# One loop over three feed-forward stages, with the squares and a multiply moved

### What does this kernel compute?

```python
def _qlora_linear(x, q, scale, bias, la, lb):
    w = _dequant(q, scale)                      # q / 7.5 - 1, times a scale per 16 columns
    base = jnp.einsum('btd,od->bto', x, w) + bias
    lora = jnp.einsum('btr,or->bto', jnp.einsum('btd,rd->btr', x, la), lb)
    return base + lora
...
h = x
for blk in range(3):
    i0, i1 = (2 * blk, 2 * blk + 1)
    y = _qlora_linear(h, qweights[i0], scales[i0], biases[i0], lora_a[i0], lora_b[i0])
    y = _layernorm(y, ln_gamma[blk], ln_beta[blk])
    y = jax.nn.gelu(y, approximate=False)
    y = _qlora_linear(y, qweights[i1], scales[i1], biases[i1], lora_a[i1], lora_b[i1])
    h = y + h
return h
```

### What was edited?

The three stages become one loop over 24 tiles `g`. Four things differ. The first projections of the next stage's tiles 0 to 2 are made in the last three tiles of a stage, as for any other tile. The squares for the statistics of the next tile are issued on ScalarE before the gelus of this tile and not after its second projection. The multiply of the even blocks of the apply pass moves from GpSimd to VectorE. The preparation of the weights `nx1` and of the LoRA weights comes after the tiles 4, 5 and 6 and not after 5, 6 and 7.

```diff
+    NG = 3 * NQ
+    def g_args(g):
+        s, qt = g // NQ, g % NQ
+        return 2 * s, 2 * s + 1, qt, slice(qt * 512, (qt + 1) * 512), g % 3, s
+
+    def y1_emit(g, l1v=None):
+        a, _, qt, qsl, slot, s = g_args(g)
+        return y_group(a, M.hT, h_qt_ready[qt], qsl, slot, l1v=l1v)
...
-    for s in range(3):
-        a, b = 2 * s, 2 * s + 1
...
-        y1q[0] = y_group(a, M.hT, h_qt_ready[0], slice(0, 512), 0)
-        y1q[1] = y_group(a, M.hT, h_qt_ready[1], slice(512, 1024), 1)
...
-        for qt in range(NQ):
+    y1q[0] = y1_emit(0)
+    y1q[1] = y1_emit(1)
...
+    for g in range(NG):
+        a, b, qt, qsl, slot, s = g_args(g)
...
+        sqvs_next = emit_sq(g + 1, (g + 1) // NQ) if g + 1 < NG else None
         for oc in range(NF):
...
-                eng1 = "gpsimd" if aslot == 0 else "vector"
...
-                g1 = p.add(eng1, lambda e, oc=oc, asl=asl, slot=slot, ab=ab:
-                           e.tensor_mul(asl, M.ySB[:, slot, oc, :], ab[:]),
-                           waits=pw, inc=("ge" if aslot == 0 else "ve"))
+            p.add("vector", lambda e, oc=oc, asl=asl, slot=slot, ab=ab:
+                  e.tensor_mul(asl, M.ySB[:, slot, oc, :], ab[:]),
+                  waits=pw, inc="ve")
...
-            if qt + 1 < NQ:
-                qmv = emit_stats_mm(qt + 1, emit_sq(qt + 1, s), s)
-                chain_emit(qt + 1, qmv)
+        if g + 1 < NG:
+            qmv = emit_stats_mm(g + 1, sqvs_next, (g + 1) // NQ)
+            chain_emit(g + 1, qmv)
...
-            if qt + 3 < NQ:
-                y1q[qt + 3] = y_group(a, M.hT, h_qt_ready[qt + 3],
-                                      slice((qt + 3) * 512, (qt + 4) * 512),
-                                      (qt + 3) % 3, l1v=l1v_next)
+        if g + 3 < NG:
+            y1q[g + 3] = y1_emit(g + 3, l1v=l1v_next)
...
-                elif qt == 5:
-                    y1_all = max(v for (_, v) in y1q.values())
+            elif qt == 4:
+                y1_all = max(y1q[gg][1] for gg in range(NQ * s, NQ * s + NQ))
                 lora_lastuse[0] = ("mm", y1_all)
                 prep_big(nx1, ("mm", y1_all), [0, 1, 2])
                 w_lora[nx0] = prep_lora(nx0, ("mm", y1_all))
-                elif qt == 6:
+            elif qt == 5:
                 prep_big(nx1, None, [3, 4, 5])
-                elif qt == 7:
+            elif qt == 6:
                 w_big[nx1] = prep_big(nx1, None, [6, 7])
```

More of the change, by code:

```diff
@@ L1211, in chain_emit @@
             bb[:], bb[:], ab[:]), inc="ve")
-    prev_y2_last = None
-    for s in range(3):
-        a, b = 2 * s, 2 * s + 1
-        if s > 0:
-            w_lora[b] = prep_lora(b, prev_y2_last)
-        y1q = {}
-        y1q[0] = y_group(a, M.hT, h_qt_ready[0], slice(0, 512), 0)
-        y1q[1] = y_group(a, M.hT, h_qt_ready[1], slice(512, 1024), 1)
[L1221 to L1224, removed]
+    NG = 3 * NQ
[5 more added lines that the diff above has]
+        return y_group(a, M.hT, h_qt_ready[qt], qsl, slot, l1v=l1v)
+    prev_y2_last = None
+    y1q = {}
+    y1q[0] = y1_emit(0)
+    y1q[1] = y1_emit(1)
+    l1v3 = y_lora(0, M.hT, h_qt_ready[2], slice(1024, 1536),
+                  extra=[("mm", y1q[1][1])])
+    y1q[2] = y1_emit(2, l1v=l1v3)
+    qmv = emit_stats_mm(0, emit_sq(0, 0), 0)
+    chain_emit(0, qmv)
+    sqx_last = None
+    for g in range(NG):
+        a, b, qt, qsl, slot, s = g_args(g)
+        cur_evs = y1q[g][0]
+        ab, bb = _ab(g)
+        if qt == 0 and s > 0:
+            w_lora[b] = prep_lora(b, prev_y2_last)
+        if g == 2 * NQ:
             for xs in (0, 1):
@@ L1227, in emit_f1 @@
                     "sync", _nop, waits=[sqx_last], inc=f"xf{xs}")
-        qmv = emit_stats_mm(0, emit_sq(0, s), s)
-        chain_emit(0, qmv)
-        for qt in range(NQ):
[L1231 to L1239, removed]
-                eng1 = "gpsimd" if aslot == 0 else "vector"
-                pw = [("ve", chain_bv[qt]), ("ae", cur_evs[oc])]
-                if p.applyscr_gate[aslot]:
-                    pw.append(p.applyscr_gate[aslot])
-                g1 = p.add(eng1, lambda e, oc=oc, asl=asl, slot=slot, ab=ab:
-                           e.tensor_mul(asl, M.ySB[:, slot, oc, :], ab[:]),
-                           waits=pw, inc=("ge" if aslot == 0 else "ve"))
[L1247 to L1259, removed]
-            if qt + 3 < NQ:
-                l1v_next = y_lora(a, M.hT, h_qt_ready[qt + 3],
-                                  slice((qt + 3) * 512, (qt + 4) * 512),
[L1263 to L1272, removed]
-            if qt + 1 < NQ:
-                qmv = emit_stats_mm(qt + 1, emit_sq(qt + 1, s), s)
-                chain_emit(qt + 1, qmv)
[L1276 to L1281, removed]
-                y1q[qt + 3] = y_group(a, M.hT, h_qt_ready[qt + 3],
-                                      slice((qt + 3) * 512, (qt + 4) * 512),
-                                      (qt + 3) % 3, l1v=l1v_next)
[L1285 to L1293, removed]
-                elif qt == 5:
-                    y1_all = max(v for (_, v) in y1q.values())
-                    lora_lastuse[0] = ("mm", y1_all)
-                    prep_big(nx1, ("mm", y1_all), [0, 1, 2])
-                    w_lora[nx0] = prep_lora(nx0, ("mm", y1_all))
-                elif qt == 6:
-                    prep_big(nx1, None, [3, 4, 5])
-                elif qt == 7:
-                    w_big[nx1] = prep_big(nx1, None, [6, 7])
@@ L1303, in emit_f1 @@
[L1303 to L1306, removed]
+        sqvs_next = emit_sq(g + 1, (g + 1) // NQ) if g + 1 < NG else None
+        gelu_vs = []
+        for oc in range(NF):
+            aslot = oc % 2
+            asl = M.apply_scr[:, aslot * 512:(aslot + 1) * 512]
+            ub = M.sqjunk[:, aslot * 512:(aslot + 1) * 512]
+            pw = [("ve", chain_bv[g]), ("ae", cur_evs[oc])]
+            if p.applyscr_gate[aslot]:
+                pw.append(p.applyscr_gate[aslot])
+            p.add("vector", lambda e, oc=oc, asl=asl, slot=slot, ab=ab:
+                  e.tensor_mul(asl, M.ySB[:, slot, oc, :], ab[:]),
+                  waits=pw, inc="ve")
+            v1 = p.add("vector", lambda e, asl=asl, ub=ub, bb=bb:
+                       e.tensor_add(ub, asl, bb[:]), inc="ve")
+            gv = p.add("scalar", lambda e, oc=oc, ub=ub, s=s: e.activation(
+                M.feat8[:, oc, :], ub, AF.Gelu,
+                bias=M.lbcol[:, s, oc:oc + 1], scale=M.lgcol[:, s, oc:oc + 1]),
+                waits=[("ve", v1), ("dc", p.dc)], inc="ae")
+            p.applyscr_gate[aslot] = ("ae", gv)
+            gelu_vs.append(gv)
@@ new lines, in emit_f1 @@
+        p.abc_gate[g % 2] = ("ae", max(gelu_vs))
+        p.ysb_gate[slot] = ("ae", max(gelu_vs))
+        g_ready = ("ae", max(gelu_vs))
+        l1v_next = None
+        if g + 3 < NG:
+            a3, _, qt3, qsl3, _, _ = g_args(g + 3)
+            l1v_next = y_lora(a3, M.hT, h_qt_ready[qt3], qsl3,
+                              extra=[("mm", y1q[g + 2][1])])
+        y2_evs, y2_last = y_group(b, M.feat8, g_ready, slice(0, 512), slot)
+        hv = 0
+        for oc in range(NF):
+            hv = p.add("vector", lambda e, oc=oc, qsl=qsl, slot=slot:
+                       e.tensor_add(M.hT[:, oc, qsl], M.hT[:, oc, qsl],
+                                    M.ySB[:, slot, oc, :]),
+                       waits=[("ae", y2_evs[oc])], inc="ve")
@@ new lines, in emit_f1 @@
+        h_qt_ready[qt] = ("ve", hv)
+        p.ysb_gate[slot] = ("ve", hv)
+        if g + 1 < NG:
+            qmv = emit_stats_mm(g + 1, sqvs_next, (g + 1) // NQ)
+            chain_emit(g + 1, qmv)
+            if g + 1 == 2 * NQ:
+                sqx_last = ("mm", qmv)
+        if s == 2:
+            emit_epilogue_qtile(p, M, io, qt,
+                                M.hT[:, :, qt * 512:(qt + 1) * 512],
+                                h_qt_ready[qt], "const",
+                                io.get("last", False))
@@ new lines, in emit_f1 @@
+        if g + 3 < NG:
+            y1q[g + 3] = y1_emit(g + 3, l1v=l1v_next)
+        if s < 2:
+            nx0, nx1 = 2 * s + 2, 2 * s + 3
+            g0 = None if s == 0 else prev_y2_last
+            if qt == 0:
+                prep_big(nx0, g0, [0, 1, 2])
+            elif qt == 1:
+                prep_big(nx0, None, [3, 4, 5])
+            elif qt == 2:
+                w_big[nx0] = prep_big(nx0, None, [6, 7])
+            elif qt == 4:
+                y1_all = max(y1q[gg][1] for gg in range(NQ * s, NQ * s + NQ))
+                lora_lastuse[0] = ("mm", y1_all)
+                prep_big(nx1, ("mm", y1_all), [0, 1, 2])
+                w_lora[nx0] = prep_lora(nx0, ("mm", y1_all))
+            elif qt == 5:
+                prep_big(nx1, None, [3, 4, 5])
+            elif qt == 6:
+                w_big[nx1] = prep_big(nx1, None, [6, 7])
@@ L1310, in _new_prog @@
+        if qt == NQ - 1:
+            y1_last = max(y1q[gg][1] for gg in range(NQ * s, NQ * s + NQ))
+            prev_y2_last = ("mm", y2_last)
```

(2 more changed lines are left out.)

### Where does the old version spend its time?

How to read it: one execution, slowest core, us unless ns; L and a number is a source line. 1 busy time by engine, 2 the same in 40 slices (tenths; PEclk the granted TensorE clock), 3 DMA queues, 4 the chain that set the end, 5 groups by cost and what they waited for, 6 DMA issues and landing times.

```text
span 8097.1 us, 56659 instructions; the slowest of 8 cores (8061.9 to 8097.1 us)
## 1 busy us (share of the span) xinstructions
PE 4778.3 (59%) x18281; PEld 1734.6 (21%) x18624; DVE 2844.0 (35%) x4889; ACT 3002.5 (37%) x4569; POOL 564.8 (7%) x660
## 2 busy tenths in 40 slices
PE   3555567776875233355456777787606656646553
PEld 1221122222221111122122222222202212212211
DVE  4433433222123666444343222212143332333444
ACT  1212344554563121122234555465412333332333
POOL 0000100000000000000000000000010111110000
PEclk8776788988987666677678888898857878878776
DMA  2011111101001122200211000100141111010111
GB/s 73 32 45 52 60 42 34 32 25 37 23 24 54 56 85 83 86 32 26 76 47 47 32 33 33 38 23 24 45 125 36 31 31 32 24 38 25 47 42 60
DMA packets 120315, 362.17 MB, mean 45 GB/s; under 512 B 24464, under 2 KB 24464, under 8 KB 120016
## 3 DMA queue, kind: packets, MB, share of 16 engines
q1 hardware_dynamic: 120016, 358.51, 13.9%
HBM read 291.07 MB, written 67.37 MB: 44 GB/s over the span
## 4 chain that ended last, share of the span: by engine, by line
PE 48%; DVE 21%; DMA 13%; ACT 9%; POOL 4%; issue 3%; SPq 2%; DVEq 0%; POOLq 0%; ACTq 0%
PE pf L790 8%; PE pf L1107 8%; PE pf L830 8%; PE pf L819 7%; ACT probs L800 4%; DMA xq<-xbuf 3%; PE pf L634 3%; PE pf L883 3%; PE pf L724 3%; PE pf L653 3%; PE pb L480 2%; DMA xbuf<-xq 2%; POOL probs L808 2%; DVE xq L570 2%; POOL apply_scr L1245 2%
## 5 line engine op out<-in xcount | busy, mean ns | idle before, releaser
L800 ACT ACTIVATE probs<-pf,negM_col 128x512 bf16<-128x512 f32 x2304 | 1582.9, 687 | 813.5 <-PE pf L790 759.8
L819 PE MATMUL pf<-probs,v_sb 128*128 128x512 bf16 x2286 | 902.6, 395 | 468.8 <-ACT probs L800 268.2
L480 PE MATMUL pb<-ident_bf,prep_bf 128*128 128x128 bf16 x1536 | 198.5, 310 | 1373.8 <-DVE prep_bf L336 461.5
L841 DVE RECIPROCAL rcp_row<-pf 1x512 f32<-1x512 f32 x128 | 428.2, 3345 | 1407.3 <-PE pf L830 1403.6
L830 PE MATMUL pf<-probs,ones_col 128*1 128x512 bf16 x2304 | 886.6, 385 | 8.3 <-ACT probs L800 3.7
L790 PE MATMUL pf<-qT,kT 128*128 128x512 bf16 x2178 | 849.9, 398 | 4.0 <-issue 4.0
L808 POOL TENSOR_SCALAR_AFFINE_SELECT probs<-probs 128x512 bf16<-128x512 bf16 x512 | 313.4, 612 | 5470.5 <-ACT probs L800 5470.5
L1119 ACT ACTIVATE ySB<-pf,bcol 128x512 bf16<-128x512 f32 x384 | 263.8, 687 | 760.1 <-PE pf L1111 757.4
L539 ACT ACTIVATE sq<-pb 128x1024 bf16<-128x1024 bf16 x128 | 130.9, 1023 | 915.3 <-DVE cols L533 915.3
L480 PEld LDWEIGHTS pb<-ident_bf,prep_bf 128*128 128x128 bf16 x1536 | 147.8, 140 | 1430.3 <-DVE prep_bf L336 423.5
L1107 PE MATMUL pf<-hT,wbuf 128*128 128x512 bf16 x1495 | 378.1, 395 | 80.0 <-ACT ySB L1119 45.5
(11 more groups left out here) (135 smaller groups left out, 5483.5 us busy)
## 6 DMA issues: line engine op xcount, KB each, us to landing
xq<-xbuf SPq DMA_DIRECT2D x128, 512.0 KB, 3.4
xbuf<-xq SPq DMA_DIRECT2D x96, 512.0 KB, 2.6
xq<-x SPq DMA_DIRECT2D x64, 512.0 KB, 3.5
rcp_bc<-rowrt SPq DMA_DIRECT2D x128, 256.0 KB, 3.3
xq4f<-xbuf SPq DMA_DIRECT2D x64, 512.0 KB, 4.5
wstage<-wqkvT SPq DMA_DIRECT2D x48, 512.0 KB, 4.3
wstage_i<-qwT SPq DMA_DIRECT2D x48, 512.0 KB, 3.7
screp<-scT SPq DMA_DIRECT2D x384, 64.0 KB, 2.4
```

The lines of the kernel that those rows point to most:

```text
L480: v = p.add("tensor", lambda e, j=j: e.transpose(M.pb[pslot][:, j, :], M.prep_bf[:, prep_slot, j * 128:(j + 1) * 128], M.ident_bf[:]), wai ...
L800: ev = p.add("scalar", lambda e, kc=kc, h=h, ps=ps: e.activation(M.probs[:, kc % 2, :], ps[:], AF.Exp, bias=M.negM_col[:, h:h + 1], scale= ...
L819: p.add("tensor", lambda e, h=h, kc=kc, pO=pO: e.matmul(pO[:], M.v_sb[:, kc, h * 128:(h + 1) * 128], M.probs[:, kc % 2, :], start=(kc == 0 ...
L841: rc = p.add("vector", lambda e, pR=pR: e.reciprocal(M.rcp_row[:], pR[0:1, :]), waits=rw, inc="ve")
```

### How fast was the old version?

| what | value |
|---|---|
| time, median of 2 runs | 8134.68 us (8118.95 to 8150.4) |
| the profiled execution's own time | 8098.64 us |
| its span, on the slowest core | 8097.1 us (cores 8061.9 to 8097.1) |
| PE busy | 4778.3 us, 59% |
| VectorE (DVE) busy | 2844.0 us, 35% |
| ScalarE (ACT) busy | 3002.5 us, 37% |
| GpSimd (POOL) busy | 564.8 us, 7% |
| chain that ended last, by engine | PE 48%, DVE 21%, DMA 13%, ACT 9%, POOL 4% |
| first and last apply pass of the three stages | 6213.9 and 8040.8 us from the start |

### What happened to the run time?

Change in run time: -2.0%.

| what | before | after |
|---|---|---|
| time, median | 8138.18 us (10 runs, 8094.23 to 8234.16) | 7947.81 us (11 runs, 7926.86 to 8020.88) |
| ratio to before, 95% interval | | 0.9803 (0.9761 to 0.9846) |
| profiled execution, fastest and slowest core | 8061.9 and 8097.1 us | 7948.4 and 8042.6 us |

The kernel became about 2% faster; the interval leaves open on which side of 2%. In some executions, whatever the kernel, the cores of a die run for a while at a lower granted clock (here the second die of the changed kernel's profiled execution, 0.768 against 0.782), so rows of the changed kernel are read from core 3 of the first die and those of the experiments from cores whose tiles in the three stages show no such stretch.

What follows compares the result with a forecast made beforehand. Order of work, not any engine's throughput, was taken to bind. Sixteen tiles at about 62.8 us (1005) plus 40 for moved preparation give 1045 against 1195.5, 150 us saved: 7983 us, range 7925 to 8045.

Steps and rivals of the forecast that it cites:

- the merged order: Stages 0 and 1: the merged loop gives each of 16 tiles a first projection as cover; such tiles took 61.7 us.
- The sum: Stages 0 and 1: 16 tiles of about 62.8 us, 1005, plus 40 for moved preparation, 1045 against 1195.5 us.
- The late preparation: Preparation moved to tile 4 waits for a first projection just queued before it: an estimated 20 us, twice, 40.
- The multiply: Apply pass: the multiply leaves GpSimd, so weight preparation no longer stands before it there; no separate size given.
- The squares: Squares before the gelu table load: gelu pass 4.2 us longer, statistics matmuls about 3.1 us shorter, per tile.
- the 14 us expected for the whole: Squares issued after the second projection again: 14 us faster than the changed kernel, between 30 faster and 5 slower.
- The way to slower: First projections cover nothing: 24 tiles pay 4.2 us, two pay 20 more, about 8275 us; chance of slower 0.02.

### Why was the prediction right?

The prediction was 7983 us, within 2% the likeliest; measured were 7947.81 us, inside its range, with a ratio of 0.9803. Times of a stretch below are between the starts of second projections on one undisturbed core: the 16 tiles of the first two stages took 1195.5 us before and 1041.8 after, stage 2 618.1 and 611.6.

**The main cause is the merged order.** Before, the last three tiles of each stage had no first projection to cover normalisation, weight preparation and gelu, so TensorE waited up to 42 us for the gelu; then three first projections of 20 us each stood alone before the next stage's first gelu. After, the same three waits are 16 to 18 us and the tile at the boundary takes 61.4 us and not 126.2. With the stages taken apart again and all else of the change kept, the two stage boundaries cost 85.4 us; with the merged loop and the moved preparation alone, the multiply and the squares as before, 96.2 of the 153.7 us gained in the first two stages were there. Taken step by step over all three stages, the 160.2 us are 97.8 for the merged loop with the moved preparation, 68.8 for the multiply and -6.4 for the early squares.

**The sum held, in part by luck.** It put every tile without the late preparation at 62.8 us and the 16 tiles at 1045 us. Measured were 1041.8 us; without the two tiles of 82.4 and 82.7 us, a mean of (1041.8 - 165.1) / 14 = 62.6. But the mean is of two errors that offset each other: ordinary tiles took 61.2 us, and the first three tiles of stage 0, with weight preparation that the sum no longer charged once the multiply had left GpSimd, took 64.5, 64.7 and 63.3 us. Stage 2, forecast to stay within a few us, gave 6.5, as the difference of two larger terms: the multiply took 14.2 us off, the early squares put 9.3 back, and the merged loop took 1.6 off. Together 160.2 us, which is also what the ratio says (0.0197 x 8138.18 = 160), against 150 forecast; the rest of the 35 us between 7983 and the median is within the scatter of the runs.

**The late preparation held.** The preparation moved to tile 4 waits for a first projection queued just before it; the prediction put an estimated 20 us on each of two tiles, without showing rows for it. With the large weight's preparation moved back by one tile, the two tiles fell from 82.4 and 82.7 to 61.2 us, 21 each, and the first two stages by 49.6. The cost is a wait on work queued just ahead of it, passed on by VectorE's program order.

**The multiply held, but was not sized by itself.** The prediction said only that preparation would no longer stand before it on GpSimd. With the squares late and the loop merged, moving the multiply from GpSimd to VectorE took the first two stages from 1099.3 to 1044.7 us, 54.6 less, and stage 2 from 616.5 to 602.3, 14.2 less. Tiles with three pieces of preparation, 71.1 and 71.8 us with GpSimd, took about 65 on VectorE.

**The squares: two terms right, one left out.** The prediction had 4.2 us more in the gelu pass and 3.1 less in the statistics, a loss of 1.1 us on the ordinary tile's 61.7. The pass from first square to last gelu took 17.35 us (17.2 forecast, though the parts it names add to 16.9), and TensorE's wait for it rose from 11.9 to 16.2 us, 4.3 more; the statistics took 3.5 us and not 6.4, 2.9 less. But the tile fell to 61.2 us. The term left out is TensorE's clock. In that tile of the kernel before, the first large matmuls of the second projection ran at 1.2 GHz (seven recorded in 3.19 us):

```profile
6499.51 3.19 PE L1107 MATMUL pf<-feat,wbuf 128*128 128x512 bf16 x7 [1.18 <-DVE l_bf L1088]
```

In the changed kernel they ran at 2.4 GHz (eight in 1.90 us), and the stretch from the LoRA matmuls to the statistics became 1.9 us shorter.

Putting the squares back alone changed the first two stages by only 2.9 us, which the spread of the cores does not resolve, and the 14 us expected for the whole came out at 6.4. There the pause was 5.3 us shorter and the statistics 2.9 longer, and in tiles whose second projection started at 1.2 GHz 2.2 us more went back to the clock (61.0 us); a tile that started at 2.4 GHz took 58.7. Which of the two levels a tile gets was not forecast and stays open.

**The way to slower did not come about.** It asked for first projections that cover nothing because the late preparation holds VectorE. The late preparation holds one tile of eight; the first projections cover the others.

### What carries over to other kernels?

Where stages are loops with a fill and a drain of their own, compare the waits of the last tiles with those of the middle ones: if work of the next stage is independent of them, one flat loop hides it there, and the gain is the length of the fill less what the drain tiles grow: here, of three first projections of 20 us at each boundary, about 43 us (85.4 for two). When such a merge forces other work earlier, look at what that work waits for: behind a gate that has only just been queued, an engine that runs in program order holds everything after it. Move only what the merge needs: here the LoRA weights, while the large weight's preparation, left where it was, gave another 42 us of the whole time (ratio 0.9752 against 0.9803). A move that shortens one pass and lengthens another by as much, as the squares do here, is not worth forecasting to the microsecond, the less so where the clock of the next matmuls can change by more than the net.

### What did the runs show of the hardware that was not expected?

Work on VectorE can be held by GpSimd. The same LoRA cast (128 x 256, f32 to bf16) took 0.29 us with the large weight prepared later, where no GpSimd multiply overlapped it, but 1.55 us in the changed kernel, from 6562.93 to 6564.48, ending 0.14 us after GpSimd's multiply:

```profile
6562.00 2.34 POOL L1036 TENSOR_TENSOR wbuf<-scrF,screp 128x1024 bf16<-128x1024 f32 x1 [5.44 <-DMA screp<-scT]
```

And the cast alone, in the kernel with the large weight prepared later:

```profile
6491.01 0.29 DVE L1051 CAST la_bf<-lora_laF 128x256 bf16<-128x256 f32 x1 [12.13 <-DMA lora_laF<-laT]
```

The Trainium skill, page "SBUF — State Buffer", section "SBUF: two separate sides", says that VectorE's two-port instructions and GpSimd share one port pair under an exclusive lock, which the first holds for its whole instruction. By that rule the cast waits until the multiply ends, and the two rows agree. The multiplies of the apply pass show the like: the six of 192 that overlap a GpSimd multiply took 1.85 to 2.15 us and not 0.69.

TensorE's granted clock differed after the same pause. With the squares late, two tiles of one core had a pause of 10.9 us and then eight LoRA matmuls that began at 1.2 GHz (3.60 and 3.27 us). The next eight matmuls of the two tiles (view by windows: stretch, us, busy us and count of PE, PEld, DVE, ACT and POOL, then granted clock, DMA share, GB/s):

```profile
6393.10:6396.60 3.50, 3.50 (x9) 1.01 (x9) 0.00 (x0) 0.00 (x0) 0.00 (x0) 0.50 0.00 0
6665.50:6667.30 1.80, 1.80 (x10) 0.60 (x8) 0.00 (x0) 0.00 (x0) 0.00 (x0) 1.00 0.03 9
```

The granted clock is 0.50 in the first, which is 1.2 GHz, and 1.00 in the second, which is 2.4 GHz. In the changed kernel those eight took 1.90 us (2.4 GHz) behind each pause of 16.2 us in stages 0 and 1, but in stage 2, behind pauses of 15.5 us, 1.90 in some tiles and 3.60 in others. So the length of the pause alone does not decide the level; what does stays open.
